# Sorted experts: stores issued behind loads, the rank ahead of the shared products, four-bank normalisations, and a plain fp32 second product from raw weights

**Trace summary.** The page is one execution under the profiler, slowest core; times in us unless marked ns, Lnnn a source line. Parts: engine busy times, 40 slices in busy tenths (PEclk is TensorE's granted clock), DMA queues, the critical chain, the costliest instruction groups (busy, mean ns, idle before and its releaser), DMA issues. The chain is left out here.

```text
span 1229.0 us, 13747 instructions
## 1 busy us (share of the span) xinstructions
PE 990.9 (81%) x5070; PEld 569.8 (46%) x5070; DVE 620.5 (50%) x1292; ACT 443.8 (36%) x720; POOL 120.5 (10%) x145
## 2 busy tenths in 40 slices
PE   1799999999489999999967763799976956777770
PEld 0333333333157766666623331565553645655550
DVE  4122222222423553553358896598994436666643
ACT  1100000001245554443358772233432215565540
POOL 2300000000200000000010036100000050111105
PEclk9899999999779999999979887779997887888895
DMA  7989999992150130000060000300000085777736
GB/s 288 417 340 410 393 390 391 389 370 108 51 224 1 69 138 1 1 1 1 1 259 1 1 1 0 139 1 1 1 1 1 11 311 186 271 273 265 271 123 205
DMA packets 30402, 193.66 MB, mean 158 GB/s; under 512 B 5007, under 2 KB 5007, under 8 KB 20480
## 3 DMA queue, kind: packets, MB, share of 16 engines
q1 hardware_dynamic: 23328, 148.03, 30.8%
q0 software_dynamic: 5872, 44.57, 10.1%
q10 hardware_dynamic: 1136, 0.18, 0.1%
HBM read 174.28 MB, written 18.36 MB: 157 GB/s over the span
## 5 line engine op out<-in xcount | busy, mean ns | idle before, releaser
L612 PE MATMUL a_en<-a_ctT,a_xnT 128*64 128x512 f32 x384 | 92.5, 625 | 8.4 <-ACT a_xnT L548 8.4
L655 PE MATMUL a_out<-a_ctx,a_a 128*64 128x512 f32 (+1 forms) x416 | 91.0, 594 | 0.0
L731 DVE TENSOR_TENSOR exp_wl<-exp_raw,exp_wh 128x1024 fp32r<-128x1024 f32 x72 | 85.8, 1222 | 9.5 <-ACT exp_wh L723 9.2
L817 DVE TENSOR_REDUCE b_nmax<-b_sc 128x1 f32<-128x512 f32 x64 | 44.2, 691 | 69.4 <-PE b_sc L926 69.4
L723 ACT ACTIVATE exp_wh<-exp_raw 128x1024 fp32r<-128x1024 f32 x72 | 73.0, 1052 | 2.3 <-DMA exp_raw<-in_experts,f_wix 2.3
L944 PEld LDWEIGHTS b_av<-b_vT,b_wT 128*128 128x128 f32 x512 | 62.7, 193 | 22.6 <-ACT b_wT L870 18.7
L944 PE MATMUL b_av<-b_vT,b_wT 128*128 128x64 f32 x512 | 71.2, 283 | 0.0
L863 ACT ACTIVATE b_wts<-b_sc,b_nmax 128x512 f32<-128x512 f32 x64 | 44.0, 688 | 62.9 <-DVE b_nmax L817 62.9
L2059 PE MATMUL f_a<-ident,f_xg 128*128 128x128 f32 x92 | 18.1, 329 | 50.9 <-DMA f_xg<-x_slots 50.8
L558 ACT ACTIVATE a_E<-a_en,a_nmax 128x1601 f32<-128x1601 f32 x8 | 12.8, 1597 | 126.9 <-DVE a_nmax L465 121.9
L642 PE MATMUL a_wsb<-a_ctx,a_wz 128*32 128x512 f32 (+1 forms) x416 | 57.9, 596 | 0.8 <-ACT a_wrow_out L565 0.8
(11 more groups left out here) (358 smaller groups left out, 2065.2 us busy)
## 6 DMA issues: line engine op xcount, KB each, us to landing
a_ctT<-in_ctxT SPq DMA_DIRECT2D x24, 2048.0 KB, 16.5
a_ctx<-in_ctx SPq DMA_DIRECT2D x16, 3072.0 KB
b_tern_raw<-in_f SPq DMA_DIRECT2D x4, 2048.0 KB, 7.7
x_slots<-c_zero SPq DMA_DIRECT2D x23, 256.0 KB, 5.6
f_xg<-x_slots SPq DMA_DIRECT2D x23, 256.0 KB, 3.7
y_slots<-f_yb SPq DMA_DIRECT2D x23, 256.0 KB, 2.6
a_ctL<-in_ctxL SPq DMA_DIRECT2D x8, 260.0 KB, 17.7
a_ctx<-in_ctx SPq DMA_DIRECT2D x16, 130.0 KB
```

The lines of the kernel that those rows point to most:

```text
L612: last = nc.tensor.matmul(en[h * T:(h + 1) * T, 512 * c:512 * c + chunk_cols(c)], xnT[:, k, b * T:(b + 1) * T], moving(p, h, c, k), start= ...
L655: last = nc.tensor.matmul(out[h * T:(h + 1) * T, :], a2[0:rows, i, h * T:(h + 1) * T], ctx[0:rows, (2 * p + h) % CS, i, :], start=(i == 0) ...
L731: nc.vector.tensor_tensor(self.wl[:, n % 2, cols], self.raw[:, n % self.RS, cols], self.wh[:, n % 2, cols].bitcast(F32), ALU.subtract) .th ...
L817: nc.vector.tensor_reduce(nmax[:, u % 4:u % 4 + 1], sc[u % 2][:], AX.X, ALU.max, negate=True)\
```

**Old kernel.**

| | us |
|---|---|
| median of 3 runs | 1222.93 |
| lowest, highest | 1219.56, 1223.91 |
| the profiled execution's own time | 1230.79 |
| its span in the profile | 1229.0 |

**Task.**

```python
def _L1_ffn_ref(x, gate_w, gate_b, W1, W2, W3, Ws1, Ws2, Ws3):
    TOPK = 2
    B, S, D = x.shape
    xt = x.reshape(-1, D)                       # 1024 tokens of 512
    T = xt.shape[0]
    E = gate_w.shape[0]                         # 8 experts, 256 wide
    logits = xt @ gate_w.T
    scores = jax.nn.softmax(logits.astype(jnp.float32), axis=-1)
    biased = scores + gate_b
    _, idx = jax.lax.top_k(biased, TOPK)
    weights = jnp.take_along_axis(scores, idx, axis=1).astype(x.dtype)
    dw = jnp.zeros((T, E), x.dtype).at[jnp.arange(T)[:, None], idx].add(weights)
    h = jax.nn.silu(jnp.einsum('td,eid->tei', xt, W1)) * jnp.einsum('td,eid->tei', xt, W3)
    y = jnp.einsum('tei,edi,te->td', h, W2, dw)
    z = jax.nn.silu(xt @ Ws1.T) * (xt @ Ws3.T) @ Ws2.T
    return (y + z).reshape(B, S, D)
...
x = x + _L0_xattn_ref(_layernorm(x), ctx, ctx, ...)   # phase a
x = x + _L0_attn_ref(_layernorm(x), ...)              # phase b
x = x + _L0_ffn_ref(_layernorm(x), ...)               # phase c
x = x + _L1_xattn_ref(_layernorm(x), ctx, ...)
x = x + _L1_attn_ref(_layernorm(x), ...)              # phase e
x = x + _L1_ffn_ref(_layernorm(x), ...)               # phase f
```

**Change tried.**

- SyncE issues store t-3 behind load t+3; before it was store t.
- `rank()` stands ahead of `shared_up(1)` on TensorE, and `place()` ahead of all shared products on VectorE.
- `Norm` uses four PSUM banks in phases b, e and f, and VectorE's copy or subtraction trails the normalisation by three blocks, before by one.
- The second product of a tile is two plain fp32 matmuls from the raw weights and a plain fp32 copy of the transposed h (`hT`, in the free half of `hp`). Its split parts and the steps that made them are gone. The shared expert keeps its split product.
- The raw weights have four buffers, before three. A buffer is free for the next gather when the tile's second product is done; before, when the low part of its last third was. The outputs go through the normalisation's buffer `xn`, and `lgT` lies in `xg`.

```diff
-
-
     def __init__(self, ph, g, ring, transposed=True, split=False, keep=False):
         self.g, self.ring = g, ring
-        self.keep = keep or not transposed
-        self.xn = ph.sb("xn", [P, NP if self.keep else 2, D])
+        self.R = len(ring) if transposed else NP
+        self.slots = NP if keep or not transposed else self.R
+        self.xn = ph.sb("xn", [P, self.slots, D])
...
         dve.wait_ge(self.s_rstd, 1)
+        lag = self.R - 1
         for p in range(NP):
-            slot = p
-            if not self.keep:
-                slot = p % 2
-                if p >= 2:
-                    dve.wait_ge(self.s_xnt, p - 1)
-            nc.vector.tensor_scalar(self.xn[:, slot, :], self.g.X[:, p, :], self.mv[:, p, 0:1], self.rstd[:, p:p + 1],
-                                    ALU.subtract, ALU.mult).then_inc(self.s_xn, 1)
-            if self.xnT is not None and p >= 1:
-                self.vector_copy(nc, dve, p - 1)
+            if p >= self.slots:
+                dve.wait_ge(self.s_xnt, p - self.slots + 1)
+            nc.vector.tensor_scalar(self.xn[:, p % self.slots, :], self.g.X[:, p, :], self.mv[:, p, 0:1],
+                                    self.rstd[:, p:p + 1], ALU.subtract, ALU.mult).then_inc(self.s_xn, 1)
+            if self.xnT is not None and p >= lag:
+                self.vector_copy(nc, dve, p - lag)
         if self.xnT is not None:
-            self.vector_copy(nc, dve, NP - 1)
+            for p in range(NP - lag, NP):
+                self.vector_copy(nc, dve, p)
+
+    def bank(self, p):
+        return self.ring[p % self.R][:].rearrange("p (k n) -> p k n", k=KC)
...
         cols = slice(p * P, (p + 1) * P)
-        bank = self.ring[p % 2][:].rearrange("p (k n) -> p k n", k=KC)
         if self.xnL is not None:
             dve.wait_ge(self.s_xnc[p % 2], p // 2 + 1)
-            nc.vector.tensor_tensor(self.xnL[:, :, cols], bank, self.xnT[:, :, cols].bitcast(F32), ALU.subtract)\
+            nc.vector.tensor_tensor(self.xnL[:, :, cols], self.bank(p), self.xnT[:, :, cols].bitcast(F32), ALU.subtract)\
                 .then_inc(self.s_xnl, 1)
...
             dve.wait_ge(self.s_xnt, p + 1)
-            nc.vector.tensor_copy(self.xnT[:, :, cols], bank).then_inc(self.s_xnc[1], 1)
+            nc.vector.tensor_copy(self.xnT[:, :, cols], self.bank(p)).then_inc(self.s_xnc[1], 1)
...
                 act.wait_ge(self.s_xnt, p + 1)
-                nc.scalar.activation(self.xnT[:, :, p * P:(p + 1) * P],
-                                     self.ring[p % 2][:].rearrange("p (k n) -> p k n", k=KC), ACT.Copy)\
-                    .then_inc(self.s_xnc[p % 2], 1)
+                nc.scalar.activation(self.xnT[:, :, p * P:(p + 1) * P], self.bank(p), ACT.Copy).then_inc(self.s_xnc[p % 2], 1)
     def tensor(self, nc, pe):
+        R = self.R
         for p in range(NP):
             pe.wait_ge(self.s_xn, p + 1)
-            if p >= 2:
-                pe.wait_ge(self.s_xnc[p % 2], p // 2)
+            if p >= R:
+                pe.wait_ge(self.s_xnc[p % 2], (p - R) // 2 + 1)
                 if self.xnL is not None:
-                    pe.wait_ge(self.s_xnl, p - 1)
+                    pe.wait_ge(self.s_xnl, p - R + 1)
             for k in range(KC):
-                last = nc.tensor.transpose(self.ring[p % 2][:, k * P:(k + 1) * P],
-                                           self.xn[:, p if self.keep else p % 2, k * P:(k + 1) * P], self.g.ident[:])
+                last = nc.tensor.transpose(self.ring[p % R][:, k * P:(k + 1) * P],
+                                           self.xn[:, p % self.slots, k * P:(k + 1) * P], self.g.ident[:])
             last.then_inc(self.s_xnt, 1)
...
         sb, sem = ph.sb, ph.sem
-        self.NE, self.IC, self.RS = NE, 2, 3
+        self.NE, self.IC, self.RS = NE, 2, 4
         self.EW = EW = 2 * KC * 256 + self.IC * D
-        self.raw = sb("raw", [P, self.RS, EW])
+        self.raw = [sb("raw0", [P, EW])]
         self.wh, self.wl = sb("wh", [P, 2, EW], F32R), sb("wl", [P, 2, EW], F32R)
...
     def load_shared(self, sp, w):
-        sp.dma_start(self.raw[:, 0, :], w["shared"]).then_inc(self.s_shared, 16)
+        sp.dma_start(self.raw[0][:], w["shared"]).then_inc(self.s_shared, 16)
...
         cols = slice(c * 1024, c * 1024 + 1024)
-        nc.scalar.activation(self.wh[:, n % 2, cols], self.raw[:, n % self.RS, cols], ACT.Copy)            .then_inc(self.s_uh if c < 2 else self.s_dh, 1)
+        nc.scalar.activation(self.wh[:, n % 2, cols], self.raw[n % self.RS][:, cols], ACT.Copy)            .then_inc(self.s_uh if c < 2 else self.s_dh, 1)
...
         cols = slice(c * 1024, c * 1024 + 1024)
-        nc.vector.tensor_tensor(self.wl[:, n % 2, cols], self.raw[:, n % self.RS, cols],
+        nc.vector.tensor_tensor(self.wl[:, n % 2, cols], self.raw[n % self.RS][:, cols],
                                 self.wh[:, n % 2, cols].bitcast(F32), ALU.subtract)            .then_inc(self.s_ul if c < 2 else self.s_dl, 1)
...
     av = [ps(f"av{i}", [P, 512]) for i in range(2)]
-    norm = Norm(ph, g, ring)
+    norm = Norm(ph, g, ring + av)
     tern.scratch(ph)
...
     pS = ps("Sp", [P, 4, 512])
-    norm = Norm(ph, g, ring)
+    norm = Norm(ph, g, ring + [pq, pk])
     s_w, s_wo, s_rope, s_m0, s_m = sem("wqkv"), sem("wo"), sem("rope"), sem("mask_zero"), sem("mask")
...
     wix = sb("wix", [P, NT], U32)
-    lgT = sb("lgT", [NE, NP * P])
     sa = sb("sa", [P, 2, 512])
...
     hh, hl = sb("hh", [P, 2, IC, 512], F32R), sb("hl", [P, 2, IC, 512], F32R)
+    exp.raw += [sb(f"raw{i}", [P, exp.EW]) for i in range(1, RS)]
     xg = sb("xg", [P, 3, D])
     xh, xl = sb("xh", [P, 2, KC, P], F32R), sb("xl", [P, 2, KC, P], F32R)
-    yb = sb("yb", [P, 3, D])
+    lgT = xg[0:NE].rearrange("p a n -> p (a n)")[:, 0:NP * P]
+    hT = [hp[:, i, 256:512].rearrange("p (c n) -> p c n", c=IC) for i in range(2)]
     pa = [ps(f"a{i}", [P, 512]) for i in range(2)]
...
     py = [ps(f"y{i}", [P, 512]) for i in range(4)]
-    norm = Norm(ph, g, pa, split=True, keep=True)
+    norm = Norm(ph, g, pa + pb, split=True, keep=True)
     yg = [t[:].rearrange("p k n -> p (k n)").bitcast(F32).rearrange("p (a n) -> p a n", n=D)
...
     s_scat, s_xg = sem("scattered"), [sem(f"tile{i}") for i in range(3)]
-    s_tx, s_xh, s_xl, s_u, s_tsa, s_thp, s_ht, s_thh, s_thl, s_ty, s_yb = (
+    s_tx, s_xh, s_xl, s_u, s_tsa, s_thp, s_ht, s_thh, s_ty, s_yb = (
         sem(n) for n in ("tileT_psum", "tile_high", "tile_low", "up_psum", "tile_silu", "tile_product", "hT_psum",
-                         "tile_h_high", "tile_h_low", "tile_y_psum", "tile_y"))
+                         "tile_h", "tile_y_psum", "tile_y"))
     s_ys, s_yg, s_c = [sem(f"tile_stored{i}") for i in range(3)], [sem(f"gathered{i}") for i in range(NP)], sem("combined")
...
                 sp.wait_ge(s_yb, t + 1)
-                sp.dma_start(ys[t * P:(t + 1) * P, :], yb[:, t % 3, :]).then_inc(s_ys[t % 3], 16)
+                sp.dma_start(ys[t * P:(t + 1) * P, :], norm.xn[:, t % 3, :]).then_inc(s_ys[t % 3], 16)
...
                 load_tile(t)
-            for t in range(NT):
+            for t in range(NT + 3):
                 if t + 3 < NT:
                     load_tile(t + 3)
-                store_tile(t)
+                if t >= 3:
+                    store_tile(t - 3)
             o = out.rearrange("(a b) t n -> (b t) a n", b=2)
...
                 n = t + 1
-                if n >= RS:
-                    pool.wait_ge(s_dl, n - RS + 1)
-                pool.indirect_dma_start(exp.raw[:, n % RS, :], None, w["experts"],
+                if n == RS:
+                    pool.wait_ge(s_dl, 1)
+                elif n > RS:
+                    pool.wait_ge(s_ty, n - RS)
+                pool.indirect_dma_start(exp.raw[n % RS][:], None, w["experts"],
                                         bass.IndirectOffsetOnAxis(ap=wix[:, t:t + 1], axis=0)).then_inc(s_raw[n % RS], 16)
...
-            def tile_h_low(t):
-                dve.wait_ge(s_thh, t + 1)
-                dve.wait_ge(s_ht, t + 1)
-                if t >= 2:
-                    dve.wait_ge(s_ty, t - 1)
-                V.tensor_tensor(hl[:, t % 2, :, 0:P], py[2 + t % 2][:, 0:256].rearrange("p (c n) -> p c n", c=IC),
-                                hh[:, t % 2, :, 0:P].bitcast(F32), ALU.subtract).then_inc(s_thl, 1)
-
             norm.vector(nc, dve)
...
             gate()
-            shared_product(0)
             place()
-            for u in range(1, NU):
+            for u in range(NU):
                 shared_product(u)
...
             add_shared(1)
-            for c in range(3):
+            for c in range(2):
                 low_weights(0, c)
...
                 low_weights(1, c)
-            for t in range(NT + 1):
-                if t >= 1:
-                    tile_h_low(t - 1)
-                if t < NT:
-                    tile_product(t)
+            for t in range(NT):
+                tile_product(t)
                 if t + 2 < NT:
...
```

(44 more changed lines are left out.)

**Predicted.** Transfers were taken to bound the tile loop at 6.4 us a tile once the load wait went. Gains of 37 (loop), 5 (rank) and 4 (normalisations), less 2 (early contention), made 44 us: 1179 us, between 1163 and 1197.

**After the run.** Run time went down by 3.4%.

| | before | changed |
|---|---|---|
| median, us (4 runs each) | 1223.42 | 1181.8 |
| lowest, highest | 1219.56, 1228.21 | 1176.4, 1188.22 |
| ratio, with its 95% interval | | 0.966 [0.9594, 0.9726] |
| profiled execution's span | 1229.0 | 1174.7 |

The changed kernel is 41.6 us faster; the interval of the ratio makes that 34 to 50 us. The two profiled executions lie 54 us apart, since that of before was slow for its kernel (1230.79 us) and that of after was the fastest of its own (1176.4), so the medians say how much and the traces say where.

The account below looks back on a forecast made before the run.

Parts of the forecast that it names:

- The loop term: Loop over 23 expert tiles in the last stage: each tile gains about 1.6 us, 37 us in all.
- The load wait goes: Expert tile loop: with loads issued about three tiles ahead, the tile-load wait in the 7.95 us chain should go.
- 6.4 us a tile, set by the transfers: Expert tile loop: transfers of 5.8 us a tile set the next cadence, 6.4 us at 0.9 busy.
- this loop at 5 to 6 us a tile: Gather, splitting, one cadence and second product, over four raw buffers: 5 to 6 us a tile, just below the transfers.
- Room on TensorE from a second product of two matmuls: Expert tile loop: second product falls from six split matmuls to two plain ones, so TensorE has room.
- The normalisations: Three normalisations: four banks in place of paired transposes give 1 to 2 us each, 4 us in all.
- Rank ahead of the second shared pair: Ahead of the tile loop: rank no longer waits for two groups of 2.81 us; 5 us gained.
- The early contention: Start of the tile loop: a third early gather competes with the first tile loads; 2 us lost.
- The other side: Tile loop: longer-held buffers starve it, landings of 18 us, about 8.2 us a tile, some 1228 us; slower: chance 0.02.

**Why the prediction held, and which of its steps did not.**

**The outcome.** 1179 us was forecast, between 1163 and 1197, and 1181.8 us was measured. The forecast was a sum of 37 us in the tile loop, 5 us from the earlier rank, 4 us from the normalisations and 2 us lost at the start of the loop. By the two traces the loop gave 32 us, the normalisations 9.8 and the rank 5.4, and nothing was lost at the start of the loop; that sums to 47 us, the medians differ by 42, and the traces were of a slow execution before and a quick one after. So part of the nearness is luck: 5 us too much in the loop stand against 6 too little in the normalisations and 2 taken off for nothing. The loop term counted 1.6 us for each of 23 tiles; from the first tile's transposes to the last one's it was 167.2 us before and 134.1 after, 1.5 us for each of 22.

**The main cause.** In the kernel before, each tile load was issued behind the store of an output four tiles older, and the chain output copy, store, load, transposes closed every 7.95 us. One round of it, in the trace of the kernel before:

```profile
1120.01 0.61 ACT f_yb L1949
...
1120.63 0.32 SPq L1723
...
1120.99 3.06 DMA f_xg<-x_slots
...
1124.10 0.67 PE f_a L2059 x4
```

Issuing the stores behind the loads took that chain away: done alone on the kernel before it gave 20 us (1205.4 against 1225.1). The normalisations and the rank alone gave another 20 (1205.2), of which their sections explain 15; by the traces the other 5 arose in phase a, in code that is the same, and why is open. Together with the store order they gave 36 (1188.3 against 1224.7). What the plain second product, the fourth raw buffer and the new release add to that was 7.5 us by the medians, 6.1 by the means (1188.3 against 1180.7 on the same chip); which of the three it is was not isolated. So these parts account for the gain, and the store order with the normalisations and the rank carries most of it.

**The load wait goes: right.** In the changed kernel no tile load behind the second tile's is on the chain, and TensorE's granted clock in the loop rose from 0.86 to 1.00. Before, the engine stood still for the tile load in each tile, 50.9 us in all; now its longest waits in the loop are for the copy of h, 18.1 us for 18 tiles.

**6.4 us a tile, set by the transfers: right in size, wrong in cause.** The cadence is 6.35 us at a DMA share of 0.94. But the chain names a loop: a second product frees a buffer, the gather takes 7.5 us to land, ScalarE splits its weights, and only then copies the h that the next second product needs. The prediction had this loop at 5 to 6 us a tile, "over four buffers". It closes over two tiles. The step that failed is the one that followed the buffers and left out the order of ScalarE's own program: the engine reaches the split of tile t+2 ahead of the copy of h of tile t, so a late gather holds the second product of a tile whose own weights have long been there. The timeline of the changed kernel shows it (ScalarE's splits, output copy, copy of h, then TensorE's second product):

```profile
1104.12 2.01 ACT L722 ACTIVATE exp_wh<-f_raw 128x1024 fp32r<-128x1024 f32 x2 [2.84 <-DMA f_raw<-in_experts,f_wix]
...
1106.04 0.57 ACT L1930 ACTIVATE f_xn<-f_y 128x512 f32<-128x512 f32 x1
1106.51 0.37 ACT L1923 ACTIVATE f_hp<-f_y 128x256 f32<-128x256 f32 x1
...
1106.94 1.98 PE L2075 MATMUL f_y<-f_raw,f_hp 128*128 128x512 f32 x4 [0.91 <-ACT f_hp L1923]
```

With the splits moved behind that copy the loop spanned three tiles, and the cadence fell to 6.0 us and the time to 1173.0 us, from 1181. There the transfers hold it: the DMA share stayed at 0.94 while the gathers' landings on the chain grew from 7.5 to over 9 us. The estimate from transfers came out so well by luck, because both limits lay within 0.4 us of one another. The Trainium skill, on the page "Perfetto Trace Analysis", in the section "Tensor Engine Instruction (MATMUL, LD_WEIGHTS)", calls ACT, DVE and GPSIMD strict FIFO; this trace agrees, with the copy of h at 1106.51 us behind a split that began at 1104.12.

**Room on TensorE from a second product of two matmuls: wrong, at little cost.** The prediction counted two plain matmuls against six split ones as less work. But each plain fp32 product of 128x512 shows as two entries, so a tile has four, not two, and they take 1.98 us together. The page of the changed kernel (line, operation, tiles, shapes, count, then busy us and mean ns of one):

```profile
L2075 PE MATMUL f_y<-f_raw,f_hp 128*128 128x512 f32 x72 | 35.4, 614 | 18.1 <-ACT f_hp L1923 18.1
```

These 72 entries are those of 18 tiles, four each; the tiles in the first buffer have a row of their own. At the full clock the six split matmuls of a tile took 1.68 us, so TensorE got 0.3 us more work a tile, and the product is on the chain once in two tiles. What the plain product saved is work on ScalarE and VectorE, 1.05 and 1.22 us a tile and the split of h. That this is where the 7.5 us came from is likely and was not tested by itself. VectorE had been in the loop between gathers: with the store order alone, a round for two tiles went through three of its low parts.

**The normalisations: right in kind, under half in size.** 4 us were forecast, from four PSUM banks in place of two, and 9.8 measured: 3.2 us in phase b, 2.6 in e, 4.0 in f. The forecast charged VectorE 0.54 and 0.69 us for each block. The chain after shows 0.46 and 0.60 (a block every 1.06 us against 1.49): where these instructions follow each other without a wait, each starts before the one ahead has ended, and the sum of their lengths is too much. In phases b and e VectorE copies only every second block, so the charge was too high there by more.

**Rank ahead of the second shared pair: right.** 5 us forecast, 5.4 us between the logits and the first scatter. **The early contention: absent.** 2 us were taken off for a third early gather; the load that the second tile waits for took 13.34 us against 13.25.

**The other side.** The prediction named buffers that are held longer as the way to a slower kernel, with gathers that land in 18 us, 8.2 us a tile and 1228 us. That did not come: from 1033 us on, those of the changed kernel landed in 7.2 to 8.0 us. The price was also summed up wrongly: by the prediction's own terms, landing, 3 us, one cadence and 4.5 us over four buffers, 18 us make (18 + 3 + 4.5)/3 = 8.5 us a tile, and it is 8.5 that gives 1228. The danger of moving the release was real in another form, and it is the store order that keeps it away: with the stores ahead of the loads again, and all else of the change kept, the kernel took 1305.6 us, at 13.5 us a tile. There the second product releases a gather that goes out 0.75 us ahead of the tile load, and the load landed in 7.7 to 8.7 us; with the gather cut to a third it landed in 3.8 us in the median and the round fell to 8.6 us. So the load was held by the gather's transfers. How much of the rest is the lower granted clock of that kernel, 0.76 in its loop against 0.89 with the third of the gather, was not isolated. The Trainium skill, on the page "DMA: Bandwidth & Descriptors", in the section "Issuing engines are not separate DMA queues", says that DMAs started by different engines run on the same 16 DMA engines and interleave; the traces agree, with GpSimd's gather and SyncE's load on separate queues and the load's landing at 7.7 to 8.7 against 3.8 us.

**What to carry to other kernels.**

When a wait is taken off the chain, find the next loop by following each engine's program order as well as the buffers: an in-order engine that waits for a late transfer also delays all that stands behind it, and a ring of four buffers can close after two. Price each remaining loop, and the transfers, separately; where they lie close together, expect the lower of the gains. And before a release of a large transfer is moved, look at what small transfer will now be issued just behind it: the same reordering of stores was worth 20 us in the kernel before and 124 us in the changed one, where the release of the gathers had been moved.

**What the runs showed of the hardware.**

- A load of 0.25 MB issued 0.75 us behind a gather of 1.5 MB on another queue landed in 7.7 to 8.7 us; issued 0.75 to 2.2 us behind a third of that, in 3.8 us in the median.
- A plain fp32 matmul of 128x512 shows as two entries in the trace, 0.43 us apart at the full granted clock (four in 1.73 us) and 0.86 us where the clock was near half of it (four in 3.43 us with the stores ahead again, 0.56 granted from 1173 to 1179 us), while one fp32r matmul of the same shape follows the next after 0.235 us. A product of three fp32r matmuls (0.70 us) was thus faster on TensorE than a plain one (0.86 us).
- Phase a, with the same code, began its first second-product at 73.4 us in one execution of the changed kernel and at 78.5 us in another; what decides between them is open.
